# A graph-attention and message-passing kernel: head 0's column in its projection, biases on GpSimd, a new order

**Profile.** The page is one execution under the profiler, slowest core; times in us unless marked ns, Lnnn a source line. Parts: engine busy times, 40 slices in busy tenths (PEclk is TensorE's granted clock), DMA queues, the critical chain, the costliest instruction groups (busy, mean ns, idle before and its releaser), DMA issues.

```text
span 198.0 us, 3780 instructions; the slowest of 8 cores (197.1 to 198.0 us)
## 1 busy us (share of the span) xinstructions
PE 185.9 (94%) x1281; PEld 168.8 (85%) x1281; DVE 147.6 (75%) x396; ACT 136.2 (69%) x284; POOL 101.7 (51%) x143
## 2 busy tenths in 40 slices
PE   0999989989989999999999999999989999999992
PEld 0969778778989898989989989899979998899792
DVE  4789999699698386586987865577775986885543
ACT  3477979969979996997699879461798167323300
POOL 5534379952557976768785658210753641131000
PEclk9999999999999999999999999999999999999999
DMA  4899440300000030030000000300000000000033
GB/s 132 239 285 237 94 174 16 106 3 0 0 3 0 2 106 5 0 106 3 0 0 0 3 0 20 89 3 0 0 0 3 0 0 3 0 0 5 0 106 106
DMA packets 8330, 9.16 MB, mean 46 GB/s; under 512 B 748, under 2 KB 7160, under 8 KB 8312
## 3 DMA queue, kind: packets, MB, share of 16 engines
q1 hardware_dynamic: 8312, 8.93, 15.5%
HBM read 7.88 MB, written 1.05 MB: 45 GB/s over the span
## 4 chain that ended last, share of the span: by engine, by line
PE 66%; ACT 7%; DVE 6%; issue 3%; ACTq 0%
PE bank L358 18%; PE bank L360 18%; PE bank L359 18%; PE bank L479 7%; ACT p L817 3%; DVE p L1215 1%; ACT p L794 1%; PE bank L589 1%; DVE q L1177 1%; PE bank L579 1%; PE bank L488 1%; DVE Wh_lo L1238 1%; PE bank L457 1%; DVE q L1255 1%; ACT h_hi L742 1%
## 5 line engine op out<-in xcount | busy, mean ns | idle before, releaser
L1219 DVE TENSOR_TENSOR pT_lo<-bank,pT_hi 128x512 fp32r<-128x512 f32 x40 | 25.9, 684 | 14.7 <-ACT pT_hi L742 14.7
L817 ACT ACTIVATE p<-p,nm 128x512 f32<-128x512 f32 x40 | 28.5, 726 | 0.0
L1596 POOL TENSOR_SCALAR yb<-yb 128x512 f32<-128x512 f32 x20 | 12.8, 654 | 26.7 <-ACT yb L842 26.7
L1177 DVE CUSTOM_DVE_ANT_0 q<-mask,bank,some 128x512 f32<-128x512 bf16 x36 | 24.8, 743 | 1.6 <-issue 1.5
L358 PE MATMUL bank<-pT_hi,Wh_hi 128*128 128x512 f32 x64 | 25.5, 398 | 0.0
L360 PE MATMUL bank<-pT_hi,Wh_lo 128*128 128x512 f32 x64 | 25.0, 391 | 0.0
L359 PE MATMUL bank<-pT_lo,Wh_hi 128*128 128x512 f32 x64 | 25.0, 390 | 0.0
L742 ACT ACTIVATE pT_hi<-bank 128x512 fp32r<-128x512 f32 x40 | 21.7, 598 | 3.5 <-PE bank L479 3.0
L1601 POOL TENSOR_TENSOR h_lo<-yb,h_hi 128x512 fp32r<-128x512 f32 x14 | 18.0, 1304 | 11.2 <-ACT h_hi L742 11.2
L479 PE MATMUL bank<-ident,p 128*128 128x128 f32 x144 | 19.3, 274 | 0.6 <-DVE pT_lo L1219 0.6
L794 ACT ACTIVATE p<-q,f1col 128x512 f32<-128x512 f32 x28 | 18.3, 723 | 0.5 <-DVE g L1177 0.4
(11 more groups left out here) (217 smaller groups left out, 589.9 us busy)
## 6 DMA issues: line engine op xcount, KB each, us to landing
p<-adj SPq DMA_DIRECT2D x2, 512.0 KB, 7.4
xb<-x SPq DMA_DIRECT2D x2, 512.0 KB, 6.8
p<-L_gnn_W_out SPq DMA_DIRECT2D x1, 1024.0 KB, 13.8
xa<-x SPq DMA_DIRECT2D x2, 256.0 KB, 3.0
y<-L_gnn_W_heads SPq DMA_DIRECT2D x2, 256.0 KB, 7.1
yb<-L_gnn_W_heads SPq DMA_DIRECT2D x2, 256.0 KB, 9.6
xa<-adj_turned SPq DMA_DIRECT2D x1, 512.0 KB, 9.3
y<-adj_turned SPq DMA_DIRECT2D x1, 512.0 KB, 10.1
```

What stands on the lines that cost most here:

```text
L817: nc.scalar.activation(p[:, t, :], p[:, t, :], ACT.Exp, bias=nm[:, n % 2, t:t + 1], accum_out=rsum[:, t:t + 1]).then_inc(unit_exp, 1)
L1177: nc.vector.tensor_tensor_reduce(out=q[:, t, :], in0=mask[:, t, :], in1=psum("row", n)[:, :], scale=some[:, t:t + 1] if n else 1.0, scalar ...
L1219: tt(pT[1][:, jt, :], psum(tr_step(n), jt)[:, :], f32(pT[0][:, jt, :]), ALU.subtract).then_inc(probs_lo, 1)
```

**Starting point.**

| what | value |
|---|---|
| time, median of 3 runs | 201.13 us |
| span of the profiled execution | 198.0 us |
| TensorE busy | 185.9 us (94%) |
| VectorE, ScalarE, GpSimd busy | 147.6, 136.2, 101.7 us |
| granted TensorE clock, mean of this core | 0.998 |
| TensorE in the chain that ended last | 66% of the span |

**Reference program.**

```python
h = maximum(_layernorm(x), 0.0)                       # x: [16, 512, 256], adj: [512, 512]
# four heads, and then one output head over their concatenation:
Wh = h @ W;  e = leaky(Wh @ a[:O] + (Wh @ a[O:]).T)   # leaky slope 0.01, masked where adj == 0
head = elu(softmax(e, axis=-1) @ Wh)
ffn = maximum(out @ w1 + b1, 0.0) @ w2 + b2
x = x + _layernorm(ffn + out) * ln_gamma + ln_beta
h = maximum(_layernorm(x), 0.0)
# message passing, W = [Wi | Wj], deg = adj.sum(axis=1):
x = x + deg[:, None] * (h @ Wi.T + b) + adj @ (h @ Wj.T)
```

**Modification.** Head 0's projection gets two more columns (`Wp` is `2 + H * O` wide) and its scalars are read from its result; the 24 narrow products of `first_column` are gone. The products that added `b2`, `b_msg` on TensorE are gone: GpSimd adds `b2` to the residual, and `deg * b_msg` to the new x. The nodes are loaded ahead of the attention vectors and normalised in halves. Head values get buffers of their own (`values`), so that head 2 of graph 0 is projected before head 0's transposes. The idle products in the first softmax and before the feed-forward step are left out, those at the start are 20 of 128 columns. The last two results are added and stored by tile. All queues have a new order, of which the diff shows the parts around these steps.

```diff
+
+VALUE_SLOT = ((0, 1, 2, 3), (0, 1, 2, 0))
+
+
+VALUE_WAITS = {(1, 0): (0, 0), (1, 1): (0, 1), (1, 2): (0, 2), (1, 3): (1, 0)}
...
@@ -88,9 +100,8 @@
 
         ident = sb("ident", [P, P])
         ident_r = sb("ident_r", [P, P], F32R)
-        Wp = pair("Wp", [P, KC, H * O])
+        Wp = pair("Wp", [P, KC, 2 + H * O])
         Wa = pair("Wa", [P, KC, 2 * H])
-        Wa_first = pair("Wa_first", [P, KC, 2])
...
+        def head_cols(h):
+            return slice(2 + h * O, 2 + (h + 1) * O)
+
+        def first_values(half):
+
+            k = bank_of("proj0", 2 * half)
+            return banks[:, k:k + 2, 0:2 + O]
+
+        def projected(b, h, half):
+
+            if (b, h) == (0, 0):
+                return first_values(half)[:, :, 2:]
+            return psum("proj", proj(b, h, half)).rearrange("p (t o) -> p t o", t=2)
+
+        def values(b, h):
+
+            return (Wh[0], Wh[1], M, WM)[VALUE_SLOT[b][h]]
 
         block = ctx.enter_context(nc.Block())
 
...
+            sp.dma_start(avec_f, a_heads.rearrange("h (j o) -> (h j) o", j=2)).then_inc(ld_avec, 16)
             for h in range(H):
                 sp.dma_start(heads_w(h), W_heads[h].rearrange("(k p) o -> p k o", p=P)).then_inc(ld_head[h], 16)
                 if h == 0:
...
                     pe.wait_ge(ids_made, 2)
                     pe.wait_ge(avec_made, 1)
                 for j in range(2):
-                    last = mm(ps[(OT + AC)[h]][:, cols(j, O)], selector(1 + 2 * h + j), avec[:, :], start=j == 0, stop=j == 1,
+                    last = mm(ps[(OT + AC)[h]][:, cols(j, O)], selector(2 * h + j), avec[:, :], start=j == 0, stop=j == 1,
                               skip_group_check=True)
                 last.then_inc(avec_psum, 1)
...
             def idle(to, count):
                 for _ in range(count):
-                    mm(to[:, 0:O], ident_r[:, :], avec[:, :], start=True, stop=True, skip_group_check=True)
+                    mm(to[:, 0:P], ident_r[:, :], ident_r[:, :], start=True, stop=True, skip_group_check=True)
 
             def idle_first(count):
                 pe.wait_ge(ids_round, 1)
-                pe.wait_ge(avec_made, 1)
                 idle(psum("proj", 0), count)
-
-            def idle_attention(count):
-                pe.wait_ge(unit_masked, NT)
-                idle(ps[OT[0]], count)
-
-            def idle_output(count):
-                idle(bank("idle", 0, unit_transposed, 1), count)
...
@@ -403,29 +431,31 @@
                 to = bank("row", 0, unit_masked, NT)
                 for k in range(KC):
                     pe.wait_ge(hT_hi, k + 1)
-                    for part in Wa_first:
-                        mm(to[:, :], part[:, k, 1:2].broadcast_to([P, P]), hT[0][:, k, :], start=k == 0 and part is Wa_first[0], stop=False,
+                    for part in Wp:
+                        mm(to[:, :], part[:, k, 1:2].broadcast_to([P, P]), hT[0][:, k, :], start=k == 0 and part is Wp[0], stop=False,
                            skip_group_check=True)
                 for k in range(KC):
                     pe.wait_ge(hT_lo, k + 1)
-                    last = mm(to[:, :], Wa_first[0][:, k, 1:2].broadcast_to([P, P]), hT[1][:, k, :], start=False, stop=k == KC - 1,
+                    last = mm(to[:, :], Wp[0][:, k, 1:2].broadcast_to([P, P]), hT[1][:, k, :], start=False, stop=k == KC - 1,
                               skip_group_check=True)
                 last.then_inc(unit_row, 1)
 
-            def first_column(half):
+            def project_first(half):
+
                 pe.wait_ge(hT_lo, KC)
-                to = bank("firstcol", half, first_col_copied, half + 1)
+                pe.wait_ge(wp_lo, 1)
                 for tt in range(2):
+                    to = bank("proj0", 2 * half + tt, values_lo_made, half + 1)
                     for k in range(KC):
-                        last = split3(to[:, cols(tt, 2)], cut(hT, ALL, k, cols(2 * half + tt)), cut(Wa_first, ALL, k),
-                                      k == 0 and tt == 0, k == KC - 1)
-                last.then_inc(first_col_psum, 1)
+                        last = split3(to[:, 0:2 + O], cut(hT, ALL, k, cols(2 * half + tt)), cut(Wp, ALL, k, slice(0, 2 + O)),
+                                      k == 0, k == KC - 1)
+                last.then_inc(values_psum, 1)
...
             def ffn_down(b, half):
 
-                if b == 0 and half == 0:
-                    pe.wait_ge(bias_made, 3)
-                if b:
-                    pe.wait_ge(elu_made, KC * LAST + half + 1)
+                pe.wait_ge(residual_made, 2 * b + half + 1)
                 to = bank("ffn2", 2 * b + half, y_scaled, 2 * b + half + 1)
                 pe.wait_ge(relu_lo_made, 2 * b + half + 1)
                 for tt in range(2):
@@ -576,10 +603,9 @@
                     for k in range(KC):
                         split3(to[:, cols(tt, O)], cut(r[b], ALL, k, cols(t)), cut(F2, ALL, k), k == 0 and tt == 0, False)
                     for k in range(KC):
-                        mm(to[:, tt * O + k * P:tt * O + (k + 1) * P], yb[:, k, cols(t)], ident[:, :], is_transpose=True,
-                           start=False, stop=False, skip_group_check=True)
-                mm(to[:, :], pick[:, 0:1].broadcast_to([P, P]), bias[:, 0:2, :].rearrange("p s o -> p (s o)"), start=False, stop=True,
-                   skip_group_check=True).then_inc(down_psum, 1)
+                        last = mm(to[:, tt * O + k * P:tt * O + (k + 1) * P], yb[:, k, cols(t)], ident[:, :], is_transpose=True,
+                                  start=False, stop=tt == 1 and k == KC - 1, skip_group_check=True)
+                last.then_inc(down_psum, 1)
 
...
@@ -597,13 +623,13 @@
                 to = bank("lin", NT * b + t, own_added, NT * b + t + 1)
                 pe.wait_ge(h3T_lo, 2 * b + t // 2 + 1)
                 for k in range(KC):
-                    split3(to[:, :], cut(h2, ALL, k, cols(t)), cut(WmT, ALL, k), k == 0, False)
-                mm(to[:, 0:O], pick[:, 0:1].broadcast_to([P, P]), bias[:, 2, :], start=False, stop=True, skip_group_check=True).then_inc(lin_psum, 1)
+                    last = split3(to[:, :], cut(h2, ALL, k, cols(t)), cut(WmT, ALL, k), k == 0, k == KC - 1)
+                last.then_inc(lin_psum, 1)
 
...
             def gather(b, t):
 
-                half, tt = divmod(t, 2)
-                to = bank("msg", 2 * b + half, result_made, 2 * b + half + 1) if tt == 0 else psum("msg", 2 * b + half)
+                n, tt = sums_place(b, t)
+                to = psum("msg", n) if tt else bank("msg", n, result_made, results(b, t if n >= 2 * NB - 1 else t + 1))
                 if b == 0 and t == 0:
                     pe.wait_ge(adj_hi, NT)
                     pe.wait_ge(adj_lo, NT)
@@ -611,84 +637,76 @@
                     pe.wait_ge(msg_lo, NT * b + jt + 1)
                     last = split3(to[:, cols(tt, O)], cut(adjT, ALL, jt, cols(t)), cut(M, ALL, jt),
                                   jt == 0 and tt == 0, jt == NT - 1)
-                if tt == 1:
-                    last.then_inc(sums_psum, 1)
-
+                last.then_inc(sums_psum, 1)
...
+
+            idle_first(20)
             spread_attention_vectors(0)
             spread_attention_vectors(1)
-            idle_first(9)
-            idle_first(10)
+            spread_attention_vectors(2)
             make_hT(0)
-            spread_attention_vectors(2)
+            first_row()
+            project_first(0)
+            project_first(1)
             spread_attention_vectors(3)
-            first_row()
-            first_column(0)
-            project(0, 0, 0)
-            first_column(1)
-            project(0, 0, 1)
             project(0, 1, 0)
             project(0, 1, 1)
+            project(0, 2, 0)
+            project(0, 2, 1)
             feature_rows(0)
-            idle_attention(5)
             transposes(0, 0)
-            idle_attention(6)
+            spread(1)
             transposes(0, 1)
-            idle_attention(7)
-            spread(1)
             feature_columns(0)
-            idle_attention(4)
             attention(0, 0)
             spread(2)
             make_hT(1)
             attention(0, 1)
             feature_rows(1)
...
             output_attention(8, 1)
-            idle_output(14)
-            idle_output(13)
             ffn_up(0, 0)
             ffn_up(0, 1)
...
-            def normalise_nodes(b):
-                act.wait_ge(ln_sh[0], b + 1)
-                for t in range(NT):
-                    nc.scalar.activation(xs[b][:, t, :], xs[b][:, t, :], ACT.Identity, bias=shift[0][:, t:t + 1],
-                                         scale=rstd[0][:, t:t + 1]).then_inc(nodes_normalised[b], 1)
+            def normalise_nodes(half):
+                act.wait_ge(ln_sh[0], half + 1)
+                for t in (2 * half, 2 * half + 1):
+                    nc.scalar.activation(xa[:, t, :], xa[:, t, :], ACT.Identity, bias=shift[0][:, t:t + 1],
```

(227 more changed lines are left out.)

350 lines of the change are left out of this document (168 added, 182 removed).

**Predicted.** The prediction took TensorE, busy for 94% of the span, to bound the kernel. Its sum was 201.1 - 3.0 - 0.7 - 1.9 - 0.4 + 0.6 = 195.7 us, between 193.0 and 199.3.

**Effect.** Slower: a run takes 4.0% more time than it did.

The changed kernel takes 209.36 us (median) against 201.12 us beside it. The ratio is 1.040, with a 95% interval of 1.032 to 1.048: about 8 us slower, where 5.4 us faster was forecast.

What follows compares the result with a forecast made beforehand.

Steps and rivals of the forecast that it cites:

- the 68 idle products: Products on TensorE said only to fill waits; leaving them out alone was to gain nothing, with no term in the sum.
- the new waits: Waits that the new order of the queues was expected to add, taking back about 0.6 us.
- The fallen clock: Strongest way to slower: TensorE stands still over 3 us before the feed-forward step, clock falls, near 203 us; slower: 0.04.
- head 2's projections: First softmax: 24 products, 3.0 us, fill the gap of 22 idle products; with scattered waits, 3.0 us counted.
- The first softmax ends about where it did: At the start: VectorE still makes both masks before the first row and is full between 15 and 20 us.
- the scattered waits: TensorE's waits up to 60 us, about 1.5 us, counted together with head 2's projections at 3.0 us.
- The biases: Twelve bias products taken off TensorE in the last 40 us, where it hardly waits: 1.9 us, all to count.
- The output scalars: Scalars taken before two eviction steps, said to shorten the chain to the last softmax by 0.7 us.
- The last results by tile: At the end: the last result in halves, estimated to give 0.4 us, half of an addition.

**Why the prediction was wrong.**

The forecast was 195.7 us, 5.4 us faster; measured were 209.4 us against 201.1 us, a ratio of 1.040.

**The largest single cause is the clock, by way of the idle products.** The forecast said that the 68 idle products filled waits and that nothing is gained by leaving them out alone, and it put their leaving at nothing in its sum. That step failed. With 49 of them left out of the kernel before and nothing else changed, it took 204.9 us, a ratio of 1.021; with idle products put back into the changed kernel it took 205.0 us in place of 209.4. From either side that is 4 us, half of the loss. Without them TensorE stood still for 3.3 us in the first softmax and 3.4 us before the feed-forward step, the granted clock fell to the 1.2 GHz level behind both, and products of 512 columns then came 0.43 us apart and not 0.23. The Trainium skill, "TensorE: Matmul & The Clock Gate", section "What's actually happening", says that the default state is throttled and that activity releases the throttle; the trace agrees, with a clock of 0.50 at 30 to 35 us behind the gap and 1.00 from 40 us on, with the products that follow.

**Over a third of these 4 us is that the cores come apart.** The idle products put back took the slowest of eight from 207.0 to 202.9 us, but the median core only from 204.2 to 201.6 us, 2.6 us in place of 4.1. The fastest and the slowest core of an execution lay 2.0 us apart before (mean over runs), 4.2 us in the changed kernel, 4.3 us in the kernel before without the 49 products, and 2.2 us in the changed kernel with them back. For the median core, the late softmax and the new waits below are the larger part of the loss: 3.8 us of 6.4.

**The fallen clock was named, but for one of two stages, and given little chance.** It was forecast only for the gap before the feed-forward step, with 203 us and a chance of 0.04 for slower by over 1%. That gap itself costs nothing, as the idle products had filled the same time: from the output attention to the feed-forward step the two kernels take 10.2 us each. What costs is the low clock behind it. Averaged over the eight cores of one execution each, the idle products put back shortened the stretch from the feed-forward step to the last product from 49.3 to 48.6 us, and the stretch from the first transposes to the second unit's attention from 22.2 to 21.0 us. The latter stretch lies right behind the gap of the first softmax, which the forecast believed filled by head 2's projections.

**"The first softmax ends about where it did" failed: it ended 4.3 us later.** On VectorE the last rows were ready at 28.9 us and not at 24.6. Two parts of that were measured. GpSimd's splits of the output weights, moved ahead of the nodes' scales, held up VectorE's operations for 2.0 us; with GpSimd's order put back the rows were ready at 26.9 us, and the median core ended 1.5 us sooner, both with and without idle products. Two swapped places on VectorE and ScalarE cost 0.8 us (rows ready at 26.15 us with them undone too). The rest, 1.5 us (26.15 - 24.6), is near the 1.35 us of the two lower halves of head 0's values (0.68 and 0.67 us) that VectorE now makes ahead of the rows, because the banks of the wider projection are needed for head 2 and for the transposes; that they are the cause is read from the list and the trace, and was not tried. The Trainium skill, "SBUF — State Buffer", section "SBUF: two separate sides", calls the pair of ports that VectorE and GpSimd share an exclusive lock held for the whole instruction. The trace agrees: a VectorE operation of 0.16 us took 1.24 us and ended with a GpSimd operation of 1.32 us.

**Head 2's projections, counted with the scattered waits at 3.0 us, gave none of it in the end.** The projections did run early. But VectorE was the engine that was full there (4.95 of 5 us between 15 and 20 us), and work moved ahead of its chain lengthened it. With clock and GpSimd's order put right, the second unit's attention still began 1.7 us later than before (47.1 against 45.4 us). From there to the output attention, the new order took 90.7 us on that core against 88.7 before: TensorE waited 2.4 us there and not 0.5. So the order added waits where there had been none, 2 us against the 0.6 us that the forecast allowed. What made each of these was not settled. One suspect, GpSimd's splits of the feed-forward weights right before the last output projection, fell: with them early again cores with whole clock ended at 201.5 us and not at 199.9.

**The biases: right in kind, too large.** The 1.9 us of bias products did leave TensorE's list (the first of them stood 45 us before the end, and not 40), but from graph 0's output attention to the last product the time fell only from 59.4 to 58.6 us (cores with whole clock, idle products and GpSimd's order put back). TensorE wasn't bound by its own list everywhere there: its waits for other engines grew from 1.2 to 1.9 us in their place.

**The output scalars, 0.7 us, gave nothing.** The row of the next unit waits in TensorE's list behind half of the output attention, and VectorE has to wait for it. Its first masked addition of the last softmax started 4.0 us behind the start of the output attention in either kernel, and the feed-forward step 10.2 us behind it.

**The last results by tile: more than forecast, and in part by luck.** From the last product to the end of the span it was 3.65 us before and 2.75 us with tiles, 0.9 us where 0.4 was forecast. The addition that was counted gave 0.3 us of it (0.43 us in place of 0.69). The rest, 0.6 us, lies behind the addition, where one store of 128 KB now follows and not two; the forecast did not count that.

**What to carry to other kernels.**

Idle products are part of the schedule: before taking them out, look at how long the engine would then stand still on every core, and at what stands right behind the gap. Work moved into a gap of TensorE is free only if the engine that makes the gap is not full; each product has an eviction, and here VectorE was busy for 4.95 of 5 us between 15 and 20 us. When two engines can hold each other up, an order that looks free on one of them has to be checked against the critical chain of the other.

**What was not expected of the hardware.**

- A VectorE operation on two elements a row took 1.24 us against 0.16 us, while GpSimd ran a 1.3 us operation on 512 elements. Small operations pay too: the whole of the 2.0 us by which GpSimd's splits made the rows late was lost on operations of 2 to 16 elements a row.
- The clock also fell behind short waits, on some cores. On core 3 of the changed kernel TensorE waited 0.85 and then 1.08 us for lower halves near 137 us, and the clock of the windows there was below 1 (0.87 and 0.79), where core 4, which waited only 0.41 us, kept 1.00 with the same list. VectorE's two operations had taken twice as long there beside a split of GpSimd:

```profile
135.88 2.82 DVE L1245 TENSOR_TENSOR h_lo<-yb,h_hi 128x512 fp32r<-128x512 f32 x2 [0.16 <-ACT h_hi L758]
```

With the idle products put back, three of eight cores still lost the clock behind a wait of 1.1 us ahead of the second unit's attention, here core 6 (products of 512 columns 0.43 us apart):

```profile
47.49 1.80 PE L520 MATMUL banks<-ident,p 128*128 128x128 f32 x8 [1.09 <-DVE pT_lo L1250]
...
49.94 0.63 PE L396 MATMUL banks<-pT_hi,Wh_lo 128*128 128x512 f32 x1
50.37 0.63 PE L394 MATMUL banks<-pT_hi,Wh_hi 128*128 128x512 f32 x1
```

The other five cores had the same wait and kept their clock there; what tells them apart is not shown.

- At the start the record of the granted clock misleads. It says 1.00 from 10 to 15 us on core 3, while products of 512 columns came 0.42 us apart, which is the pace of the low level. The slow start was not what made the first unit late: its attention started at 34.5 us on this core and at 34.6 us on core 4, where the products had come 0.23 us apart from the start:

```profile
12.45 0.63 PE L435 MATMUL banks<-hT_hi,Wp_hi 128*128 128x512 f32 x1
12.87 0.63 PE L435 MATMUL banks<-hT_hi,Wp_lo 128*128 128x512 f32 x1
```
